# The last sums of an attention and expert layer: from two engines by batch to VectorE alone in five pieces, with loads from two queues

## Chip, cores and metric

The kernel runs on one core of a Trainium2 chip. The metric is the device time of one execution in microseconds (us); the median of several executions counts.

## The reference, cut to what matters

The input has 4 batches of 512 tokens with 128 features. A layer norm, attention with 16 heads and a residual come first. Then each token goes to two of eight experts, and what the two return, weighted, is multiplied by a gate per batch and added to the token. The changed part computes the last two lines.

```python
x = x + ga * attn(h, Wq, Wk, Wv, Wo)
h = layernorm(x) * (1 + cb) + sb
...
for e in range(N_EXPERTS):
    tok, slot = jnp.nonzero(top_ids == e, size=CAPACITY, fill_value=(N, 0))
    w = probs_pad[tok, slot][:, None]
    xin = x_pad[tok]
    ...
    out = out.at[tok].add(y * w)
x = x + gb * out[:N].reshape(Bq, Tq, D)
```

## The kernel before, in words

Tokens lie in tiles of 128: 4 batches (B) of 4 tiles (TB), 16 tiles in all. Attention takes most of the time, and its order is written out by hand over five engines. Tokens are then scattered by expert into `slot_rows` in DRAM, loaded back in four pieces (line 515), and go through the experts. The result of an expert, weighted, lies in `y_sb` (line 1294), and GpSimd scatters it, 128 rows at a time in 16 indirect transfers, into `choice_rows` in DRAM (line 697). That buffer has two halves: row n of the first is what the first expert returned for token n, row n of the second is from the second expert.

When all 16 scatters have landed (`s_back`, line 517), SP issues eight loads of 256 KB from it into `y12`, for each batch the first and the second half (line 521), each batch on a semaphore of its own, `s_y[b]`. The sums are made by `combine` (line 391): three operations on some tiles of a batch, each waiting for the one before. Line 398 adds the two halves into `ysum`, line 400 multiplies by the gate of the batch, `mod_row`, line 402 adds the residual `x_sb`. VectorE does batch 0, batch 2 and tiles 1 to 3 of batch 3, in this order (DVE_SHARE, line 389); GpSimd does batch 1 and tile 0 of batch 3 (POOL_SHARE, line 388) behind its last scatter. When all four tiles of a batch are done (`fin_ok[b]`), SP issues its store of 256 KB (line 525), batch by batch in order, and at the end waits for all four stores (line 527). ScalarE has nothing to do behind the gate of the last expert (line 853), and TensorE nothing behind its last product.

In the profile several names go by the buffer they lie in: `y12` is shown as `qk`, `ysum` as `sq`, `y_sb` as `qk_rest`, the gates of the experts as `xn`. DVE is VectorE, ACT is ScalarE, POOL is GpSimd, and SPq and ACTq are the queues from which SP and ScalarE issue transfers.

Of the kernel before, what the change touches and what calls it, by code (L numbers as in the profile page):

```python
# [24 lines left out]
ALU = mybir.AluOpType  # L25
# [3 lines left out]
P = 128  # L29
# [11 lines left out]
def adaln_moe_program(nc, x, wq, wk, wv, wo, router_w, router_b, w_up, v_gate, w_out, c, wmod, out):  # L41
    B, S, E = x.shape
    H, D = 16, 8
    NE, _, FH = w_up.shape
    N = B * S
    CAP = 256
    assert E == P and H * D == E and S % P == 0 and FH % P == 0 and CAP % P == 0
    TB = S // P
# [5 lines left out]
    SC = SLOTS // P  # L54
# [25 lines left out]
    out_v = out.rearrange("b (t p) e -> p (b t) e", p=P)  # L80
# [4 lines left out]
    choice_rows = nc.dram_tensor("choice_rows", (2 * N, E), F32, kind="Internal").ap()  # L85

    with ExitStack() as ctx:
        def sb(name, shape, dt=F32):
            return ctx.enter_context(nc.sbuf_tensor(name, list(shape), dt))

        def sem(name):
            return ctx.enter_context(nc.semaphore(name))
# [25 lines left out]
        mod_row = sb("mod_row", [P, B, 4, E])  # L118
# [4 lines left out]
        x_sb = sb("x_sb", [P, NT, E])  # L123
# [55 lines left out]
        def room(buf, letters):  # L179
            return buf.rearrange(f"p {' '.join(letters)} -> p ({' '.join(letters)})")  # L180
# [11 lines left out]
        y12 = room(qk[:, :, :, :], "bws").rearrange("p (k t e) -> p k t e", k=2, e=E)  # L192
# [3 lines left out]
        sq_room = room(sq[:, :, :, :], "iws")  # L196
# [2 lines left out]
        zeros = sq_room[:, 0:FILL]  # L199
        NEMPTY = 2  # L200
        empty_rows = xn_room[:, 0:SC // NEMPTY * ROW].rearrange("p (k r) -> p k r", r=ROW)
        ysum = sq_room[:, 0:S * B].rearrange("p (b t e) -> p b t e", b=B, e=E)
        hT_room = room(hT[:, :, :], "is")
        xT = hT_room[:, 0:2 * CAP].rearrange("p (i s) -> p i s", i=2)
        second = sb("second", [P, SC])
# [75 lines left out]
        def work_bank(kind, job):  # L281

            b, n, _, _, bank = job
            if b == B - 1:
                return bank
            return front_bank(kind, n) if kind in ("wo", "logit", "place") else back_bank(kind, n)


        s_x = [sem(f"s_x{b}") for b in range(B)]
        s_c, s_wmod, s_wv, s_wo, s_rw, s_ew = (  # L290
            sem(n) for n in ("s_c", "s_wmod", "s_wv", "s_wo", "s_rw", "s_ew"))
# [5 lines left out]
        s_scat = [sem(f"s_scat{i}") for i in range(2)]  # L297
        s_xs = [sem(f"s_xs{i}") for i in range(PIECES)]
        s_back = sem("s_back")
        s_y = [sem(f"s_y{b}") for b in range(B)]  # L300
        s_out = [sem(f"s_out{b}") for b in range(B)]
        dve_step, pool_step = sem("dve_step"), sem("pool_step")
        wide_ok = sem("wide_ok")
        ident_ok, consts_ok, sums_ok, stack_clear, empty_ok, vop_clear, tok_ok, idx_ok = (
# [32 lines left out]
        slot_t, slot_ok, up_mm, gate_mm, gate_ok, hid_ok, dn_mm, dn_ok = (  # L337
            sem(n) for n in ("slot_t", "slot_ok", "up_mm", "gate_mm", "gate_ok", "hid_ok", "dn_mm", "dn_ok"))
        second_ok, wpart_ok, slotw_ok = (sem(n) for n in ("second_ok", "wpart_ok", "slotw_ok"))
        ysum_ok, ysum_pool = sem("ysum_ok"), sem("ysum_pool")  # L340
        fin_ok = [sem(f"fin_ok{b}") for b in range(B)]

        def front_read(turn):

# [37 lines left out]
        def columns(job, kind, width):  # L382

            _, _, t0, t1, _ = job
            return ps[:, work_bank(kind, job), t0 * width:t1 * width]


        POOL_SHARE = ((1, (0, TB)), (B - 1, (0, 1)))
        DVE_SHARE = ((0, (0, TB)),) + tuple((b, (0, TB)) for b in range(2, B - 1)) + ((B - 1, (1, TB)),)

        def combine(eng, ops, n, b, t0, t1):


            tiles = slice(b * TB + t0, b * TB + t1)
            step = ysum_ok if ops is nc.vector else ysum_pool
            y = ysum[:, b, t0:t1, :]
            eng.wait_ge(s_y[b], 32)
            ops.tensor_tensor(y, y12[:, 0, tiles, :], y12[:, 1, tiles, :], ALU.add).then_inc(step, 1)  # L398
            eng.wait_ge(step, 2 * n + 1)
            ops.tensor_tensor(y, y, mod_row[:, b, 3:4, :].broadcast_to([P, t1 - t0, E]), ALU.mult).then_inc(step, 1)  # L400
            eng.wait_ge(step, 2 * n + 2)
            ops.tensor_tensor(y, y, x_sb[:, tiles, :], ALU.add).then_inc(fin_ok[b], t1 - t0)

        block = ctx.enter_context(nc.Block())

# [2 lines left out]
        def _(sp):  # L408
# [106 lines left out]
                sp.dma_start(xs[:, chunks, :], slot_rows.rearrange("(k p) r -> p k r", p=P)[:, chunks, :]  # L515
                             ).then_inc(s_xs[i], 16)
            sp.wait_ge(s_back, 16 * SC)
            cr = choice_rows.rearrange("(k t p) e -> p k t e", k=2, p=P)
            for b in range(B):
                for k in range(2):  # L520
                    sp.dma_start(y12[:, k, b * TB:(b + 1) * TB, :], cr[:, k, b * TB:(b + 1) * TB, :]
                                 ).then_inc(s_y[b], 16)
            for b in range(B):
                sp.wait_ge(fin_ok[b], TB)
                sp.dma_start(out_v[:, b * TB:(b + 1) * TB, :], ysum[:, b, :, :]).then_inc(s_out[b], 16)
            for b in range(B):
                sp.wait_ge(s_out[b], 16)


        @block.gpsimd  # L530
        def _(pool):
# [161 lines left out]
            for e in range(NE):  # L693
                pool.wait_ge(slotw_ok, e // EP + 1)
                pool.wait_ge(dn_ok, e + 1)
                for k in range(e * CC, (e + 1) * CC):
                    nc.gpsimd.indirect_dma_start(  # L697
                        out=choice_rows, out_offset=bass.IndirectOffsetOnAxis(ap=back[:, k:k + 1], axis=0),
                        in_=y_sb[:, k, :], in_offset=None, bounds_check=2 * N - 1, oob_is_err=False).then_inc(s_back, 16)
            for n, (b, tiles) in enumerate(POOL_SHARE):  # L700
                combine(pool, nc.gpsimd, n, b, *tiles)


        @block.scalar
        def _(act):
# [106 lines left out]
            for b in range(B):  # L812
                for g in range(G):
                    u = b * G + g
                    for t in range(TB):
                        now = g * TB + t
                        for r, h in enumerate(KEY_ORDER):
                            n = (u * TB + t) * HU + r
# [26 lines left out]
            for e in range(NE):  # L845
                act.wait_ge(slot_t, e + 1)
                if e >= 2:
                    act.wait_ge(up_mm, e - 1)
                nc.scalar.activation(xT[:, e % 2, :], ps[:, e % 2, 0:CAP], ACT.Copy).then_inc(slot_ok, 1)  # L849
                act.wait_ge(gate_mm, e + 1)  # L850
                if e >= 2:
                    act.wait_ge(hid_ok, e - 1)
                nc.scalar.activation(gate[:, e % 2, :], ps[:, 4 + e % 2, :], ACT.Silu).then_inc(gate_ok, 1)  # L853


        @block.vector
        def _(dve):
# [360 lines left out]
            for b in range(B):  # L1218
                for now in range(G * TB):
                    s = b * G * TB + now  # L1220
                    for r in range(HU):
                        n = s * HU + r + LEAD
# [55 lines left out]
            for e in range(NE + 1):  # L1278
# [10 lines left out]
                if e >= 1:  # L1289
# [3 lines left out]
                    cs = slice(d * CC, (d + 1) * CC)  # L1293
                    nc.vector.tensor_tensor(y_sb[:, cs, :], ps[:, 6 + d % 2, 0:CC * E].rearrange("p (k e) -> p k e", e=E),
                                            slot_w[:, cs, None].broadcast_to([P, CC, E]), ALU.mult).then_inc(dn_ok, 1)
            for n, (b, tiles) in enumerate(DVE_SHARE):
                combine(dve, nc.vector, n, b, *tiles)


        @block.tensor  # L1300
# [361 lines left out]
```

## Time and profile before

| What | us |
|---|---|
| Median of 3 runs | 313.09 |
| The three runs | 313.04, 313.09, 315.11 |
| The profiled execution: its own time | 313.36 |
| Its span, from the first to the last instruction | 311.3 |
| VectorE busy | 237.6 (76%) |
| GpSimd busy | 134.3 (43%) |
| ScalarE busy | 177.7 (57%) |

The times in rows of the trace count from the start of the span. A row of the timeline gives start, duration, engine, line, operation, tile written and tiles read. A share of an engine is an average over the whole span and tells little about the last 20 us: there only two engines and the transfers work.

### The profile page before, as it was taken

To read this page: it belongs to the slowest core of one execution; us is meant where nothing else is said; L and a number is where in the kernel's file an instruction comes from. 1 tells how busy PE (TensorE), PEld (TensorE's weight loads), DVE (VectorE), ACT (ScalarE), POOL (GpSimd) and SP (SyncE) were. 2 spreads that over 40 slices of the span, in tenths; PEclk is the share of its full clock that TensorE was granted. 3 is DMA by queue.
4 is the path that set the end of the run, shared out by engine and by line. 5 is a ranking of instruction groups with operands and counts; after the bars stand their busy time and mean duration, and the time that the engine had idled before them with its cause. 6 is when DMAs were issued, how large, how long until landed. Compare 5 with 4: busy or idle time off the path is not lost.

```text
span 311.3 us, 5182 instructions
## 1 busy us (share of the span) xinstructions
PE 255.0 (82%) x1622; PEld 111.3 (36%) x1622; DVE 237.6 (76%) x632; ACT 177.7 (57%) x355; POOL 134.3 (43%) x157
## 2 busy tenths in 40 slices
PE   6768796988897998999998999998989697999000
PEld 6333241121221232322332322232317597899000
DVE  4977798999999999999999999999323530345045
ACT  2453344788787779678779687778892220322000
POOL 7224756998005723005513004604027763167434
PEclk9598799899999999999999999999999989999755
DMA  7254200168611351012454263400000003211193
GB/s 206 66 177 147 83 0 1 36 197 319 214 53 58 100 189 59 1 58 83 142 179 122 71 192 88 152 0 1 4 3 21 4 15 81 61 51 42 42 295 105
DMA packets 30026, 28.93 MB, mean 93 GB/s; under 512 B 4975, under 2 KB 24878, under 8 KB 29744
## 3 DMA queue, kind: packets, MB, share of 16 engines
q1 hardware_dynamic: 27792, 26.16, 26.5%
q0 software_dynamic: 1536, 2.05, 2.0%
q10 hardware_dynamic: 672, 0.40, 0.4%
q8 instruction: 13, 0.21, 0.3%
q14 instruction: 13, 0.11, 0.1%
HBM read 15.12 MB, written 14.52 MB: 95 GB/s over the span
## 4 chain that ended last, share of the span: by engine, by line
DVE 43%; PE 27%; issue 9%; POOL 8%; DMA 6%; ACT 5%; SPq 1%; POOLq 0%; ACTq 0%; DVEq 0%
DVE neg_max L976 29%; PE ps L1444 7%; PE ps L1432 6%; POOL choice_rows L697 4%; POOL slot_rows L660 3%; ACT probs L822 3%; PE ps L1421 3%; DVE xn L911 2%; DVE max_pair L988 2%; PE ps L1342 2%; PE ps L1363 2%; DMA qk<-choice_rows 2%; PE ps L1326 1%; PE ps L1629 1%; PE ps L1493 1%
## 5 line engine op out<-in xcount | busy, mean ns | idle before, releaser
L976 DVE TENSOR_REDUCE neg_max<-ps 128x1 f32<-128x512 f32 x256 | 158.8, 679 | 3.6 <-PE ps L1421 3.1
L822 ACT ACTIVATE probs<-ps 128x512 f32<-128x512 f32 x256 | 136.9, 602 | 37.7 <-PE ps L1432 37.2
L1432 PE MATMUL ps<-q_op,k_op 56*128 56x512 bf16 x256 | 78.3, 385 | 11.2 <-ACT probs L822 7.2
L1421 PE MATMUL ps<-k_op,q_op 54*128 54x512 bf16 x256 | 82.7, 390 | 3.3 <-DVE neg_max L976 2.7
L1444 PE MATMUL ps<-probs,v_op 128*32 128x512 f32 x512 | 69.0, 611 | 2.1 <-ACT probs L822 2.1
L660 POOL DMA_INDIRECT slot_rows<-routed,dest x32 | 31.7, 991 | 43.0 <-DVE dest L1147 34.5
L1432 PEld LDWEIGHTS ps<-q_op,k_op 56*128 56x128 bf16 x256 | 18.8, 94 | 87.1 <-ACT probs L822 74.3
L1421 PEld LDWEIGHTS ps<-k_op,q_op 54*128 54x128 bf16 x256 | 19.7, 93 | 28.6 <-DVE neg_max L976 25.0
L1373 PE MATMUL ps<-ident 128*128 128x128 f32 x191 | 26.3, 300 | 3.1 <-POOL ident L534 1.6
L557 POOL COPY v_op<-v_raw 128x128 f32<-128x128 f32 x16 | 4.5, 291 | 53.6 <-PE ps L1444 47.9
L1373 PEld LDWEIGHTS ps<-ident 128*128 128x128 f32 x191 | 24.5, 156 | 4.1 <-issue 2.5
L697 POOL DMA_INDIRECT choice_rows<-qk_rest,back x16 | 15.5, 971 | 17.4 <-DVE slot_w L1276 12.5
L1444 PEld LDWEIGHTS ps<-probs,v_op 128*32 128x32 f32 x512 | 10.1, 108 | 18.8 <-issue 11.6
L1629 PE MATMUL ps<-hT,qk_part 128*128 128x256 f32 x64 | 15.3, 383 | 0.3 <-ACT hT L849 0.3
L1286 DVE TENSOR_TENSOR xn<-ps,xn 128x512 f32<-128x512 f32 x8 | 5.5, 692 | 11.1 <-PE ps L1629 11.1
L853 ACT ACTIVATE xn<-ps 128x512 f32<-128x512 f32 x8 | 4.8, 597 | 14.0 <-PE ps L1629 14.0
L1629 PEld LDWEIGHTS ps<-hT,qk_part 128*128 128x128 f32 x64 | 11.5, 190 | 1.8 <-ACT hT L849 0.5
L398 DVE TENSOR_TENSOR sq<-qk 128x512 f32<-128x512 f32 (+1 forms) x3 | 2.7, 902 | 11.5 <-DMA qk<-choice_rows 11.5
L849 ACT ACTIVATE hT<-ps 128x256 f32<-128x256 f32 x8 | 3.0, 379 | 12.8 <-PE ps L1616 12.8
L625 POOL TENSOR_SCALAR minus_mean<-mv 128x4 f32<-128x4 f32 (+1 forms) x5 | 1.1, 229 | 19.6 <-DVE var_eps L1036 19.5
L735 ACT ACTIVATE sq<-ps 128x512 f32<-128x512 f32 x8 | 4.8, 599 | 8.4 <-PE ps L1342 8.4
L542 POOL TENSOR_TENSOR rstd<-var_eps,root 128x4 f32<-128x4 f32 x4 | 4.1, 1029 | 12.3 <-DVE var_eps L868 12.3
(171 smaller groups left out, 312.1 us busy)
## 6 DMA issues: line engine op xcount, KB each, us to landing
q_op<-q_stack SPq DMA_DIRECT2D x32, 108.0 KB
k_op<-k_stack SPq DMA_DIRECT2D x32, 108.0 KB
choice_rows<-sq SPq DMA_DIRECT2D x2, 1024.0 KB, 7.4
qk<-choice_rows SPq DMA_DIRECT2D x8, 256.0 KB, 4.4
q_stack<-qk_part SPq DMA_DIRECT2D x4, 384.0 KB, 2.5
k_stack<-qk_part SPq DMA_DIRECT2D x4, 384.0 KB, 2.5
slot_rows<-xn SPq DMA_DIRECT2D x2, 528.0 KB, 3.7
probs<-slot_rows SPq DMA_DIRECT2D x4, 264.0 KB, 3.6
```

Source lines behind the costliest of these rows:

```text
L660: nc.gpsimd.indirect_dma_start(out=slot_rows, out_offset=bass.IndirectOffsetOnAxis(ap=dest[:, b % 2, j:j + 1], axis=0), in_=routed[:, b % ...
L697: nc.gpsimd.indirect_dma_start(out=choice_rows, out_offset=bass.IndirectOffsetOnAxis(ap=back[:, k:k + 1], axis=0), in_=y_sb[:, k, :], in_o ...
L822: nc.scalar.activation(probs[:, t % 2, h, :], ps[:, back_bank("key", n), :], ACT.Exp).then_inc(exp_ok, 1)
L911: last = nc.vector.tensor_scalar(xn[:, t, :], x_sb[:, t, :], mv[:, t, 0:1], rstd[:, t:t + 1], ALU.subtract, ALU.mult)
L976: nc.vector.tensor_reduce(out=neg_max[:, n // QT % 2, col:col + 1], in_=ps[:, front_bank("query", n), :], axis=AX.X, op=ALU.max, negate=Tr ...
L988: nc.vector.tensor_tensor(low, whole, high, ALU.subtract).then_inc(mlo_ok, 1)
L1342: mm(ps[:, bank, :], w[:, :], hT[:, b % 2, :], start=True, stop=True).then_inc(done, 1)
L1373: nc.tensor.transpose(ps[:, bank, 0:P], ident[:, :], ident[:, :])
L1421: mm(ps[:, front_bank("query", n), :], q_op[rows, u % G, h % HS, t * P:(t + 1) * P], k_op[rows, u % G, h % HS, :], start=True, stop=True). ...
L1432: mm(ps[:, back_bank("key", n), :], k_op[rows, g, h % HS, t * P:(t + 1) * P], q_op[rows, g, h % HS, :], start=True, stop=True).then_inc(ke ...
L1444: last = mm(ps[32 * h:32 * h + 32, PV_BANK, :], v_op[:, g, t, h, :], probs[:, t % 2, h, :], start=(t == 0 and u % 2 == 0), stop=(t == TB - ...
L1629: last = mm(ps[:, bank + e % 2, f * CAP:(f + 1) * CAP], w[:, e, f * P:(f + 1) * P], xT[:, e % 2, :], start=True, stop=True)
```

## The change

The sums are cut into five pieces that don't follow the batches: tiles 0 to 3, 4 to 7, 8 to 10, 11 to 13, 14 and 15. VectorE makes all of them. For each piece SP loads the first half of `choice_rows`, and ScalarE, which now waits for `s_back` too, loads the second half. Where a piece spans two batches (the fourth), the multiply is two instructions. Each piece is stored by SP when its third operation is done. GpSimd's part and `combine` are gone.

```diff
+        FINAL = ((0, 4), (4, 8), (8, 11), (11, 14), (14, 16))
+        choice_v = choice_rows.rearrange("(k t p) e -> p k t e", k=2, p=P)
...
-        POOL_SHARE = ((1, (0, TB)), (B - 1, (0, 1)))
-        DVE_SHARE = ((0, (0, TB)),) + tuple((b, (0, TB)) for b in range(2, B - 1)) + ((B - 1, (1, TB)),)
-
-        def combine(eng, ops, n, b, t0, t1):
...
             sp.wait_ge(s_back, 16 * SC)
-            cr = choice_rows.rearrange("(k t p) e -> p k t e", k=2, p=P)
-            for b in range(B):
-                for k in range(2):
-                    sp.dma_start(y12[:, k, b * TB:(b + 1) * TB, :], cr[:, k, b * TB:(b + 1) * TB, :]
-                                 ).then_inc(s_y[b], 16)
-            for b in range(B):
-                sp.wait_ge(fin_ok[b], TB)
-                sp.dma_start(out_v[:, b * TB:(b + 1) * TB, :], ysum[:, b, :, :]).then_inc(s_out[b], 16)
-            for b in range(B):
-                sp.wait_ge(s_out[b], 16)
+            for i, (t0, t1) in enumerate(FINAL):
+                sp.dma_start(y12[:, 0, t0:t1, :], choice_v[:, 0, t0:t1, :]).then_inc(s_y[i], 16)
+            for i, (t0, t1) in enumerate(FINAL):
+                sp.wait_ge(fin_ok[i], 1)
+                sp.dma_start(out_v[:, t0:t1, :], ysum[:, t0:t1, :]).then_inc(s_out[i], 16)
+            for i in range(len(FINAL)):
+                sp.wait_ge(s_out[i], 16)
...
-            for n, (b, tiles) in enumerate(POOL_SHARE):
-                combine(pool, nc.gpsimd, n, b, *tiles)
...
                 nc.scalar.activation(gate[:, e % 2, :], ps[:, 4 + e % 2, :], ACT.Silu).then_inc(gate_ok, 1)
+            act.wait_ge(s_back, 16 * SC)
+            for i, (t0, t1) in enumerate(FINAL):
+                act.dma_start(y12[:, 1, t0:t1, :], choice_v[:, 1, t0:t1, :]).then_inc(s_y[i], 16)
...
-            for n, (b, tiles) in enumerate(DVE_SHARE):
-                combine(dve, nc.vector, n, b, *tiles)
+            def both(i):
+
+                t0, t1 = FINAL[i]
+                dve.wait_ge(s_y[i], 32)
+                nc.vector.tensor_tensor(ysum[:, t0:t1, :], y12[:, 0, t0:t1, :], y12[:, 1, t0:t1, :], ALU.add).then_inc(both_ok, 1)
+
+            def gated(i):
+
+                for b in range(B):
+                    t0, t1 = max(FINAL[i][0], b * TB), min(FINAL[i][1], (b + 1) * TB)
+                    if t0 < t1:
+                        last = nc.vector.tensor_tensor(ysum[:, t0:t1, :], ysum[:, t0:t1, :],
+                                                       mod_row[:, b, 3:4, :].broadcast_to([P, t1 - t0, E]), ALU.mult)
+                last.then_inc(gated_ok, 1)
+
+            for i, (t0, t1) in enumerate(FINAL):
+                both(i)
+                dve.wait_ge(both_ok, i + 1)
+                gated(i)
+                dve.wait_ge(gated_ok, i + 1)
+                nc.vector.tensor_tensor(ysum[:, t0:t1, :], ysum[:, t0:t1, :], x_sb[:, t0:t1, :], ALU.add).then_inc(fin_ok[i], 1)
```

## Rows read from the trace of the kernel before

**Rows 1.** Chain that ended last, from 290 us: start, us, engine or transfer, line

```profile
292.09 2.26 DMA choice_rows<-qk_rest,back
...
294.36 0.36 SPq L521
...
294.76 0.51 SPq L521
...
297.34 4.90 DMA qk<-choice_rows
```

**Rows 2.** Stretches: length, busy time by engine, clock, DMA share, GB/s

```profile
295.30:295.80 0.50, 0.00 (x0) 0.00 (x0) 0.00 (x0) 0.00 (x0) 0.00 (x0) 0.50 0.31 79
295.80:296.30 0.50, 0.00 (x0) 0.00 (x0) 0.00 (x0) 0.00 (x0) 0.00 (x0) 0.50 0.95 285
296.30:297.00 0.70, 0.00 (x0) 0.00 (x0) 0.00 (x0) 0.00 (x0) 0.00 (x0) 0.50 1.09 320
297.00:298.00 1.00, 0.00 (x0) 0.00 (x0) 0.03 (x1) 0.00 (x0) 0.00 (x0) 0.50 0.97 292
...
309.00:309.90 0.90, 0.00 (x0) 0.00 (x0) 0.00 (x0) 0.00 (x0) 0.00 (x0) 0.50 0.95 288
```

**Rows 3.** Timeline from 284 us to the end: start, us, engine, line

```profile
285.25 0.60 ACT L853 ACTIVATE xn<-ps 128x512 f32<-128x512 f32 x1 [1.75 <-PE ps L1629]
...
297.97 0.69 DVE L398 TENSOR_TENSOR sq<-qk 128x512 f32<-128x512 f32 x1 [9.44 <-DMA qk<-choice_rows]
298.69 0.69 DVE L400 TENSOR_TENSOR sq<-sq,mod_row 128x512 f32<-128x512 f32 x1
299.49 0.69 DVE L402 TENSOR_TENSOR sq<-sq,x_sb 128x512 f32<-128x512 f32 x1
300.21 8.32 SPq L525 DMA_DIRECT2D out<-sq  x4
300.34 1.26 POOL L398 TENSOR_TENSOR sq<-qk 128x512 f32<-128x512 f32 x1 [7.28 <-DMA qk<-choice_rows]
301.67 1.26 POOL L400 TENSOR_TENSOR sq<-sq,mod_row 128x512 f32<-128x512 f32 x1
302.27 1.21 DVE L398 TENSOR_TENSOR sq<-qk 128x512 f32<-128x512 f32 x1 [2.09 <-DMA qk<-choice_rows]
303.08 1.52 POOL L402 TENSOR_TENSOR sq<-sq,x_sb 128x512 f32<-128x512 f32 x1
303.52 1.64 DVE L400 TENSOR_TENSOR sq<-sq,mod_row 128x512 f32<-128x512 f32 x1
...
307.57 0.56 DVE L402 TENSOR_TENSOR sq<-sq,x_sb 128x384 f32<-128x384 f32 x1
```

**Rows 4.** Line 521, its first and its last load: start, time from issue to landing

```profile
L521 SPq DMA_DIRECT2D qk<-choice_rows x1: 360/360/360, 294.4 to 294.4; - x1
DMA to landing us min/median/max: 2.8/2.8/2.8
...
L521 SPq DMA_DIRECT2D qk<-choice_rows x1: 749/749/749, 298.8 to 298.8; - x1
DMA to landing us min/median/max: 5.0/5.0/5.0
```

**Rows 5.** Line 525, its last store

```profile
L525 SPq DMA_DIRECT2D out<-sq x1: 372/372/372, 308.2 to 308.2; - x1
DMA to landing us min/median/max: 2.2/2.2/2.2
```

**Rows 6.** The page: span

```profile
span 311.3 us, 5182 instructions
```

**Rows 7.** Waits of SP's queue from 299 us: total, times, longest

```profile
SPq L525 <- POOL sq L402: 3.9, 1, 3.9
```

**Rows 8.** The kernel's start: line 410's first load, and ScalarE's load beside it

```profile
L410 SPq DMA_DIRECT2D x_sb<-in_L_attn_x x1: 439/439/439, 0.8 to 0.8; - x1
DMA to landing us min/median/max: 3.5/3.5/3.5
...
wmod_sb<-in_L_wmod ACTq DMA_DIRECT2D x1, 384.0 KB, 4.5
```

**Rows 9.** Line 1294 on VectorE, from 284 us: busy us, mean ns

```profile
L1294 DVE TENSOR_TENSOR qk_rest<-ps,slot_w 128x256 f32<-128x256 f32 x3 | 1.3, 425 | 1.0 <-PE ps L1639 0.7
```

More of the change, by code:

```diff
@@ L201, in adaln_moe_program @@
         empty_rows = xn_room[:, 0:SC // NEMPTY * ROW].rearrange("p (k r) -> p k r", r=ROW)
-        ysum = sq_room[:, 0:S * B].rearrange("p (b t e) -> p b t e", b=B, e=E)
+        ysum = sq_room[:, 0:S * B].rearrange("p (t e) -> p t e", e=E)
         hT_room = room(hT[:, :, :], "is")
@@ L299, in adaln_moe_program @@
         s_back = sem("s_back")
-        s_y = [sem(f"s_y{b}") for b in range(B)]
-        s_out = [sem(f"s_out{b}") for b in range(B)]
+        s_y = [sem(f"s_y{i}") for i in range(len(FINAL))]
+        s_out = [sem(f"s_out{i}") for i in range(len(FINAL))]
         dve_step, pool_step = sem("dve_step"), sem("pool_step")
@@ L339, in adaln_moe_program @@
         second_ok, wpart_ok, slotw_ok = (sem(n) for n in ("second_ok", "wpart_ok", "slotw_ok"))
-        ysum_ok, ysum_pool = sem("ysum_ok"), sem("ysum_pool")
-        fin_ok = [sem(f"fin_ok{b}") for b in range(B)]
+        both_ok, gated_ok = sem("both_ok"), sem("gated_ok")
+        fin_ok = [sem(f"fin_ok{i}") for i in range(len(FINAL))]
         def front_read(turn):
@@ L385, in columns @@
             return ps[:, work_bank(kind, job), t0 * width:t1 * width]
-        POOL_SHARE = ((1, (0, TB)), (B - 1, (0, 1)))
-        DVE_SHARE = ((0, (0, TB)),) + tuple((b, (0, TB)) for b in range(2, B - 1)) + ((B - 1, (1, TB)),)
-        def combine(eng, ops, n, b, t0, t1):
[L394 to L402, printed above, removed]
         block = ctx.enter_context(nc.Block())
```

## Prediction

> **What bounds the kernel now.** I read the timeline of the last 27 us first, then the chain that ended last, then the landings of single transfers. From 294 us on nothing but the last sums runs. The chain [rows 1] goes from the landing of the last scattered rows (292.09 + 2.26 = 294.35) to SP's issue of eight loads of 256 KB, through one of them to VectorE, and through VectorE's sums to the last store. The reader is to see four things there.
>
> First, the loads are late, not long: SP issues the first at 294.36 and the second at 294.76 [rows 1]. No byte moves until 295.3, then the DMA engines are 31% busy for half a microsecond and 95% after it [rows 2]. VectorE's first sum, which needs both, starts at 297.97 [rows 3]. So the pair lands at 297.96, and the first transfer alone, 2.8 us after its issue, at 297.16 [rows 4]. The second pair lets GpSimd start at 300.34, the third VectorE at 302.27 [rows 3].
>
> Second, VectorE does its first four tiles in 2.21 us (297.97 to 299.49 + 0.69 = 300.18): three operations of 0.69 and 0.14 of gaps. Then it idles until 302.27.
>
> Third, from there it works beside GpSimd, and the same operations take 1.21 and 1.64 us. The timeline shows why: the one of 302.27 ends at 303.48, 0.55 behind the end of GpSimd's multiply (301.67 + 1.26 = 302.93), and the one of 303.52 ends at 305.16, 0.56 behind GpSimd's add (303.08 + 1.52 = 304.60). It finishes its input only once GpSimd's instruction is through. Loads are no such brake: the first sums ran at 0.69 with the DMA engines 97% busy (297 to 298) [rows 2, 3].
>
> Fourth, the end: VectorE is done at 307.57 + 0.56 = 308.13, the last store of 256 KB is issued at 308.16 and lands 2.2 us later [rows 5], at 310.36, and the span ends at 311.3 [rows 6], 0.94 behind it. The store of batch 1 meanwhile had waited 3.9 us for GpSimd [rows 7], but no later store hung on that.
>
> **The change, part by part.** It touches nothing ahead of 294.36. All that follows is one sum: start of the first sum + VectorE's work + last store + tail.
>
> *Loads.* SP issues five loads instead of eight, ScalarE the other five. ScalarE's last operation ends at 285.25 + 0.60 = 285.85 [rows 3], and nothing is behind its new wait but these issues, so the wait costs nobody anything; SP's wait is the old one. Both queues see the last scatter at 294.35. The second half of the first piece is then issued at 294.36 instead of 294.76, 0.40 earlier. The trace shows no two 256 KB loads of these rows started together, so I bound it: not before 297.16, where the first load lands now with the next behind it, and, if nothing is gained, 297.96. A row against a gain: at the start of the kernel, where ScalarE issues a 384 KB load and one of 4-byte elements beside it, SP's first load of 256 KB took 3.5 us [rows 8], which would be 297.86 here. I take the issue time saved, because in that first half microsecond the engines stand two thirds idle: 297.96 - 0.40 = 297.56. VectorE starts at 297.58, as it does now about 0.01 to 0.02 behind the landing.
>
> *VectorE's work.* It now has all 16 tiles, GpSimd none. From the rows: an operation on 4 tiles 0.69, on 3 tiles 0.56 (the last one, with GpSimd done) [rows 3]; on 2 tiles 0.43, from a multiply of the same width whose one source is PSUM [rows 9]; that is 0.13 a tile, so 0.30 for one (an estimate from these three). Pieces one and two: 2.21 each. Piece three: 3 x 0.56 + 0.14 = 1.82. Piece four spans two batches, so its multiply is two instructions, of 1 and 2 tiles: 0.56 + 0.30 + 0.43 + 0.56 + 0.14 = 1.99. Piece five: 3 x 0.43 + 0.14 = 1.43. Together 9.66. Its own eleven tiles undisturbed would be 2.21 + 2.21 + 1.82 = 6.24, so GpSimd's five put 3.4 more on the path. Two things pay for them: the idle time from 300.18 to 302.27 (2.1), and the brake on the seven tiles behind it, which take 308.13 - 302.27 = 5.86 instead of 2.21 + 1.82 = 4.03 (1.8). If GpSimd's instructions were no brake, the operations of 302.27 and 303.52 would have been slow for another reason and would stay so: + 1.5.
>
> *Later pieces.* VectorE is through piece one at 299.79. The second pair lands at 300.3 now; earlier by the same 0.40 it is there at 299.9, so I add a wait of 0.1. Piece three needs 1.44 MB landed by 302.1; now 1.57 MB are there at 302.24, of which 0.13 MB at 292 GB/s is 0.4 us, so it is in time with about 0.3 to spare (less what store one takes). The last load now lands at 298.8 + 5.0 = 303.8 [rows 4], and piece five is due at 305.9. Store one leaves at 299.8 instead of 300.21 and shares the engines with the last loads, as now.
>
> *Last store and tail.* The last store carries 2 tiles instead of 4. Of the 2.2 us, the bytes flow for some 0.9 (309.0 to 309.9, at 288 GB/s) [rows 2]; half of that is 0.45, so between 1.75 and 2.2, and I take 1.8. Five stores instead of four cost nothing: each goes out while VectorE is at the next piece, and only the last is on the path. The tail of 0.94 stays; a few semaphores more change nothing that I can price.
>
> *Sum.* 297.58 + 0.1 + 9.66 = 307.34; 0.03 to the issue, 1.8 to the landing, 0.94: span 310.11, against 311.3, so 1.2 us less. The profiled execution took 313.36 for a span of 311.3, 0.27 more than the median of 313.09. Its own time becomes 312.2, the median 311.9: 0.4%, which a measurement of this kernel (about 1%) can't tell from nothing.
>
> **Rivals.** In each, end = start of the first sum + 12.43 + waits, with 12.43 = 9.66 + 0.03 + 1.8 + 0.94.
>
> *The engines, not the issues, set the loads.* From 295.8 on the 16 engines are 95% busy [rows 2]; a second queue can't make them faster, and only the first half microsecond speaks for a gain. Then piece two still lands at 300.3 however early piece one is there, VectorE starts it at 300.3, and 7.45 for four pieces and 2.77 for store and tail give 310.5: 0.8 less, 312.3. The Trainium skill, DMA: Bandwidth & Descriptors, section "Issuing engines are not separate DMA queues", has the rule: transfers started by different engines run on the same 16 DMA engines and interleave, and starting them from several saves only the sequencer's time to issue. The trace bears it out in the 95%; it also leaves the 0.40 of issue time, which is why this is a rival and not my forecast.
>
> *VectorE alone is the bound.* Two queues fill the engines from the first byte, piece one lands at 297.16 and piece two before 299.4, with no wait: 297.18 + 12.43 = 309.6, 1.7 less, 311.4. For it: the 31% of 295.3 to 295.8. Against it: the 3.5 us of the kernel's start.
>
> *Slower: the landings bunch.* With two rings open, the second piece's packets go beside the first's, and piece one is complete only when most of piece two has moved. For it: when the first load landed now (0.26 MB, at 297.16), the stretches [rows 2] add up to 0.45 MB moved, so the transfers behind it already take part. Whole bunching means 1.05 MB: 0.41 MB by 297.0, the rest at 292 GB/s until 299.2, and 0.55 from the last byte to the landing (the first pair's 0.52 MB had moved at 297.4 and landed at 297.96). The first sum then starts at 299.8, end 312.2, 0.9 more than now: 314.0. It decides the sign from a first sum later than 311.3 - 12.43 = 298.87 on. Against it: landings so far came in the order of issue, 0.8 us apart for the first two.
>
> *The change doesn't do what it says:* if the brake on VectorE's sums were not GpSimd, the end is 311.6, 0.3 more, 313.4. The two operations that end a constant 0.55 behind a GpSimd instruction speak against it.
>
> **How the numbers follow.** My forecast (297.58) has 0.48; engines set the loads 0.22; VectorE alone 0.15; bunching 0.11; no brake removed 0.04. The predicted time is the first's, 311.9. The range must hold 311.4 to 312.3, and the runs of before scatter by 0.3 (313.04 to 313.36, one at 315.11 aside); below, an early first landing with a gap or two less between operations reaches 310.9; above, partial bunching up to an end a little later than now, 313.4. Beyond it lies most of the bunching case. All cases named end within 1% (309.96 to 316.2), so the chances for a change over 1% are what I allow for something unseen, 0.03 either way.
>
> **What would show it.** Right: the first sum at 297.4 to 297.7; each operation on VectorE at 0.69, 0.56, 0.43, none over 0.8; no idle stretch of VectorE over 0.3 us between the first sum and the last; GpSimd silent after 293.1; last store issued at about 307.4 and landing 1.8 later; span near 310.1. Wrong: a first sum after 298 (the second queue gave nothing, or worse), idle time of VectorE ahead of the third to fifth piece (loads or stores set the pace), operations over 1 us with GpSimd silent, or a last store that takes 2.2 with half the bytes.

## The result, and the profile after

| | before | changed |
|---|---|---|
| Median of 20 executions, us | 313.18 | 311.38 |
| Range of the 20 | 311.03 to 320.63 | 306.95 to 318.03 |
| Profiled execution, span | 311.3 | 309.0 |
| Last stretch: SP's first issue of the last loads to the end of the span | 16.94 | 15.13 |

The ratio of the two kernels is 0.9897, with an interval of 0.986 to 0.9933: about 1% faster, where 0.4% was forecast. The two medians differ by 1.80 (0.6%). The ratio leaves out executions over 1.5% above the fastest of the same kernel, which takes away nine of the changed kernel's 20 (fastest 306.95) and four of those of before (fastest 311.03), and the profiles of one_queue, beside_gpsimd and aligned_two below are of executions left out like this. The change touches only the last stretch, and that is 1.81 shorter. So the result is read from the stretch: executions of one kernel scatter by more than all of its parts.

The timeline of the changed kernel from 282 us on:

```profile
293.87 2.80 SPq L506 DMA_DIRECT2D qk<-choice_rows  x5
293.88 2.89 ACTq L838 DMA_DIRECT2D qk<-choice_rows  x5
297.91 0.69 DVE L1285 TENSOR_TENSOR sq<-qk 128x512 f32<-128x512 f32 x1 [9.88 <-DMA qk<-choice_rows]
298.64 0.69 DVE L1292 TENSOR_TENSOR sq<-sq,mod_row 128x512 f32<-128x512 f32 x1
299.36 0.69 DVE L1301 TENSOR_TENSOR sq<-sq,x_sb 128x512 f32<-128x512 f32 x1
299.97 0.69 DVE L1285 TENSOR_TENSOR sq<-qk 128x512 f32<-128x512 f32 x1
...
304.27 0.63 DVE L1292 TENSOR_TENSOR sq<-sq,mod_row 128x128 f32<-128x128 f32 x2
...
306.32 0.42 DVE L1301 TENSOR_TENSOR sq<-sq,x_sb 128x256 f32<-128x256 f32 x1
```

These rows answer to [rows 3]. The first sum starts 4.04 after the issue (297.91 - 293.87); before it was 3.61 (297.97 - 294.36). From there VectorE works without a pause until 306.74, 8.83 in all against 10.16 before (297.97 to 308.13), and no operation takes more than 0.69 where two took 1.21 and 1.64. The next piece begins 0.08 before the last operation ends (299.97 against 299.36 + 0.69), and the third operation stands 0.03 behind the second, where it stood 0.11 behind in the first piece of before.

Stretches of the changed kernel, with columns as in [rows 2]:

```profile
294.80:295.30 0.50, 0.00 (x0) 0.00 (x0) 0.00 (x0) 0.00 (x0) 0.00 (x0) 0.50 0.59 113
295.30:295.80 0.50, 0.00 (x0) 0.00 (x0) 0.00 (x0) 0.00 (x0) 0.00 (x0) 0.50 0.75 132
295.80:296.50 0.70, 0.00 (x0) 0.00 (x0) 0.00 (x0) 0.00 (x0) 0.00 (x0) 0.50 1.05 287
296.50:297.50 1.00, 0.00 (x0) 0.00 (x0) 0.00 (x0) 0.00 (x0) 0.00 (x0) 0.50 1.15 344
...
298.50:299.50 1.00, 0.00 (x0) 0.00 (x0) 0.93 (x3) 0.00 (x0) 0.00 (x0) 0.50 1.15 344
```

The first half microsecond of data moves at 113 GB/s instead of 79, the second at 132 instead of 285. Over both together the loads begin slower with two queues. The transfers by queue (packets, MB, share), from 1.0 to 2.0 us behind the issue, show it again. Before (295.36 to 296.36), where SP issues all loads:

```profile
q1 hardware_dynamic: 396, 0.20, 70.0%
```

and changed (294.87 to 295.87):

```profile
q1 hardware_dynamic: 274, 0.14, 72.9%
q10 hardware_dynamic: 5, 0.00, 0.8%
```

Queue 1 is SP's (in the kernel before all of these loads are in it), queue 10 ScalarE's. ScalarE's load is issued within 0.01 of SP's, but its packets begin only at the end of this microsecond, and SP's queue alone moves less than it did before. Later the changed kernel's loads run at 344 GB/s, where those of before had 281 to 303 (297 to 301 us). The last store, issued at 306.77, carries half the bytes:

```profile
L509 SPq DMA_DIRECT2D out<-sq x1: 372/372/372, 306.8 to 306.8; - x1
DMA to landing us min/median/max: 1.8/1.8/1.8
```

It lands 1.8 later, as taken from [rows 5], at about 308.55, and the span ends 0.4 to 0.5 behind that instead of 0.94 (times to landing are given to 0.1). The instructions that end the program, which the profile puts on line 87, say why: each engine has a DRAIN there, and in both kernels the span ends some 0.2 behind the last of them to be through. Before, type with count, duration and start:

```profile
L87 POOLq DRAIN  x1: 4705/4705/4705, 306.4 to 306.4; - x1
...
L87 SPq DRAIN  x1: 13/13/13, 310.6 to 310.6; - x1
...
L87 SPq EVENT_SEMAPHORE  x1: 17/17/17, 311.2 to 311.2; - x1
```

and changed:

```profile
L87 POOLq DRAIN  x1: 7402/7402/7402, 289.2 to 289.2; - x1
...
L87 SPq DRAIN  x1: 13/13/13, 308.8 to 308.8; - x1
...
L87 SPq EVENT_SEMAPHORE  x1: 17/17/17, 309.0 to 309.0; - x1
```

GpSimd's drain ends at 306.4 + 4.7 = 311.1 in the kernel before. SP had been ready since 310.6; the program ended with GpSimd. GpSimd's last operation had ended at 307.05 (the waits of SP's stores show nothing of this), so its drain is through 4.0 later. In the changed kernel GpSimd's last scatter ends at 292.56 and its drain at 296.6, again 4.0 later, and nobody waits.

### The profile page after: what moved, and what is told of

Same layout as the page of the kernel before. It is cut to its first block, busy times and chain, and to the rows that moved or that the text cites. A ratio compares the mean times of both kernels' runs of the same rounds, so it can differ in the third digit from the quotient of the medians.

```text
span 309.0 us, 5182 instructions
## 1 busy us (share of the span) xinstructions
PE 254.6 (82%) x1622; PEld 111.0 (36%) x1622; DVE 237.2 (77%) x639; ACT 177.7 (57%) x355; POOL 128.0 (41%) x151
## 3 DMA queue, kind: packets, MB, share of 16 engines
HBM read 15.12 MB, written 14.52 MB: 96 GB/s over the span
## 4 chain that ended last, share of the span: by engine, by line
PE 39%; DVE 31%; issue 9%; POOL 8%; ACT 7%; DMA 5%; POOLq 1%; SPq 0%; ACTq 0%
DVE neg_max L961 17%; PE ps L1448 12%; PE ps L1436 10%; ACT probs L804 5%; PE ps L1425 4%; POOL choice_rows L681 4%; POOL slot_rows L644 3%; DVE xn L896 2%; PE ps L1346 2%; PE ps L1367 2%; DVE max_pair L973 1%; PE ps L1330 1%; DMA qk<-choice_rows 1%; PE ps L1633 1%; DMA x_sb<-in_L_attn_x 1%
## 5 line engine op out<-in xcount | busy, mean ns | idle before, releaser
L1436 PE MATMUL ps<-q_op,k_op 56*128 56x512 bf16 x256 | 79.1, 391 | 10.9 <-ACT probs L804 7.9
L1285 DVE TENSOR_TENSOR sq<-qk 128x512 f32<-128x512 f32 (+2 forms) x5 | 2.9, 580 | 9.9 <-DMA qk<-choice_rows 9.9
```

Of the source, the lines that this page charges most:

```text
L1436: mm(ps[:, back_bank("key", n), :], k_op[rows, g, h % HS, t * P:(t + 1) * P], q_op[rows, g, h % HS, :], start=True, stop=True).then_inc(ke ...
```

## The experiments

Eleven kernels, each read by the same stretch, from SP's first issue of the last loads to the end of the span, and by its parts: the first sum (start, after the issue), VectorE's part (start of the first sum to the end of the last), and what lies behind. Span ends are known to 0.05, and each row is one profile of one execution. VectorE's part and what lies behind repeat well: 8.82 to 8.83 in three kernels with the same pieces and nothing beside them (changed, late_gpsimd, one_semaphore), and 2.25 to 2.32 wherever the last store has 2 tiles and GpSimd has stopped early. The first sum scatters: 3.90 to 4.36 in the five kernels whose loads are those of the changed one. So a difference of a few tenths that lies in the first sum is not read as an effect.

| Kernel | first sum | VectorE | behind | stretch | median, beside that of before |
|---|---|---|---|---|---|
| before | 3.61 | 10.16 | 3.17 | 16.94 | |
| changed | 4.04 | 8.83 | 2.26 | 15.13 | 311.38, 313.18 |
| no_gpsimd | 3.55 | 9.04 | 2.72 | 15.31 | 310.88, 313.64 |
| late_gpsimd | 4.09 | 8.82 | 4.41 | 17.32 | 313.34, 313.64 |
| beside_gpsimd | 4.36 | 11.77 | 2.28 | 18.41 | 314.44, 313.12 |
| two_queues_only | 3.90 | 9.87 | 3.14 | 16.91 | 313.56, 313.12 |
| one_queue | 3.62 | 9.18 | 2.32 | 15.12 | 311.93, 313.64 |
| four_pieces | 4.19 | 8.30 | 2.72 | 15.21 | 311.65, 313.64 |
| inc_by_four | 3.93 | 9.17 | 2.30 | 15.40 | 309.41 (two executions), 313.68 |
| one_semaphore | 3.90 | 8.82 | 2.25 | 14.97 | 311.25, 313.12 |
| small_first | 2.70 | 10.01 | 2.25 | 14.96 | 311.17, 313.12 |
| aligned_one | 2.72 | 10.18 | 2.30 | 15.20 | 311.51, 313.68 |
| aligned_two | 2.85 | 10.71 | 2.25 | 15.81 | 312.88, 313.68 |

**GpSimd's share alone.** The kernel before, with GpSimd's tiles given to VectorE:

```diff
-        POOL_SHARE = ((1, (0, TB)), (B - 1, (0, 1)))
-        DVE_SHARE = ((0, (0, TB)),) + tuple((b, (0, TB)) for b in range(2, B - 1)) + ((B - 1, (1, TB)),)
+        POOL_SHARE = ()
+        DVE_SHARE = tuple((b, (0, TB)) for b in range(B))
```

> The kernel before with GpSimd's share given to VectorE and nothing else: four pieces by batch, loads from SP alone. Theory (GpSimd leaving is the whole gain, by its brake on VectorE and by its drain at the end, 4.06 after its last instruction): first sum at 3.6, four pieces in 8.5 to 8.9, last store 2.2 and 0.45 behind it, last stretch 15.0 to 15.3 against 16.94. Rival (the pieces and the second queue bring it): the five tiles more on VectorE are paid for by nothing, 16.5 to 17.5.

15.31, within 0.01 of the theory's range: 1.63 of the 1.81 come from GpSimd's leaving, with loads and pieces as they were. VectorE does five tiles more in 1.1 less, and what lies behind shrinks by 0.45 with a last store of the same size. VectorE's part, 9.04, is above the 8.5 to 8.9 expected, as it waits 0.36 for the second pair of loads. The ratio of whole executions is 0.9914 (0.988 to 0.9948).

**GpSimd at the end, off VectorE's way.** The changed kernel and one small memset, whose output nobody reads:

```diff
+            pool.wait_ge(fin_ok[len(FINAL) - 1], 1)
+            nc.gpsimd.memset(gap[:, :], 0.0)
```

> The changed kernel with one small memset on GpSimd of a buffer that is no longer read, behind VectorE's last sum. Theory: the program ends only when GpSimd's drain is through, 4.06 after its last instruction; the memset runs at 13.0 after SP's first issue, the drain ends at 17.1, and the last stretch is 17.3 instead of 15.13. Rival: the drain is just idle time that ends with the other engines, and the stretch stays 15.1 to 15.3.

17.32, as the theory had it. First from its timeline, then from its line 87:

```profile
307.06 0.10 POOL L685 MEMSET gap<- 128x4 f32 x1 [14.29 <-DVE sq L1303]
```

```profile
L87 POOLq DRAIN  x1: 4123/4123/4123, 307.0 to 307.0; - x1
L87 SPq DRAIN  x1: 13/13/13, 309.1 to 309.1; - x1
L87 SPq EVENT_SEMAPHORE  x1: 17/17/17, 311.3 to 311.3; - x1
```

An instruction of 0.10 costs 2.2: SP is done at 309.1, and the program ends at 311.3, when GpSimd's drain is through. The wait of SP on the end of the program, 0.2 in the changed kernel, is 2.3 here; in the kernel before it was 0.6.

**GpSimd beside VectorE, done in time.** Three operations of 4 tiles on buffers that nobody reads any more:

```diff
+            v2 = v_raw[:, 2, :, :]
+            pool.wait_ge(s_y[1], 32)
+            link(nc.gpsimd.tensor_tensor(v2, v_raw[:, 0, :, :], v_raw[:, 1, :, :], ALU.add))
+            link(nc.gpsimd.tensor_tensor(v2, v2, mod_row[:, 1, 3:4, :].broadcast_to([P, TB, E]), ALU.mult))
+            nc.gpsimd.tensor_tensor(v2, v2, x_sb[:, 4:8, :], ALU.add)
```

> The changed kernel, with three operations of 4 tiles on GpSimd on buffers that nothing reads any more, started when piece two has landed. Their drain ends at about 13.9 after SP's first issue, before the end. Theory (an instruction of GpSimd holds back VectorE's of two inputs until it is through): VectorE's operations that fall beside them end 0.4 to 0.6 behind a GpSimd instruction, take up to 1.6, and the last stretch grows from 15.13 to 16.4 to 17.0. Rival (the slow operations of the kernel before came from the transfers under way or from waiting for data): VectorE stays at 0.69, 0.56, 0.42 and the stretch at 15.1 to 15.3.

The direction is the theory's; the size is beyond its range, 18.41. Its timeline:

```profile
303.27 1.74 POOL L686 TENSOR_TENSOR v_raw<-v_raw 128x512 f32<-128x512 f32 x1 [7.19 <-DMA qk<-choice_rows]
303.81 1.75 DVE L1290 TENSOR_TENSOR sq<-qk 128x512 f32<-128x512 f32 x1
...
305.09 1.59 POOL L687 TENSOR_TENSOR v_raw<-v_raw,mod_row 128x512 f32<-128x512 f32 x1
305.59 1.63 DVE L1297 TENSOR_TENSOR sq<-sq,mod_row 128x512 f32<-128x512 f32 x1
306.76 1.59 POOL L688 TENSOR_TENSOR v_raw<-v_raw,x_sb 128x512 f32<-128x512 f32 x1
307.26 1.64 DVE L1306 TENSOR_TENSOR sq<-sq,x_sb 128x512 f32<-128x512 f32 x1
308.82 0.54 DVE L1290 TENSOR_TENSOR sq<-qk 128x384 f32<-128x384 f32 x1
```

Each of VectorE's three operations ends 0.54 to 0.55 behind one of GpSimd (305.56 behind 305.01, 307.22 behind 306.68, 308.90 behind 308.35), and they take 1.63 to 1.75 instead of 0.69. All three were hit, one behind the other, so the cost in VectorE's part is 2.9, not the 1.3 to 1.9 expected; the rest of the 3.28 is a first sum 0.32 later. The Trainium skill, SBUF — State Buffer, section "SBUF: two separate sides", says that VectorE and GpSimd share a pair of SBUF ports as an exclusive lock: an operation with two inputs in SBUF against a GpSimd operation that reads SBUF waits for the whole other instruction. The constant 0.55 agrees with it.

**The second queue alone.** The kernel before, each batch's second half loaded from ScalarE's queue:

```diff
-                for k in range(2):
-                    sp.dma_start(y12[:, k, b * TB:(b + 1) * TB, :], cr[:, k, b * TB:(b + 1) * TB, :]
-                                 ).then_inc(s_y[b], 16)
+                sp.dma_start(y12[:, 0, b * TB:(b + 1) * TB, :], cr[:, 0, b * TB:(b + 1) * TB, :]
+                             ).then_inc(s_y[b], 16)
...
+            act.wait_ge(s_back, 16 * SC)
+            cr1 = choice_rows.rearrange("(k t p) e -> p k t e", k=2, p=P)
+            for b in range(B):
+                act.dma_start(y12[:, 1, b * TB:(b + 1) * TB, :], cr1[:, 1, b * TB:(b + 1) * TB, :]
+                              ).then_inc(s_y[b], 16)
```

> The kernel before, with the second half of each batch loaded from ScalarE's queue and nothing else: GpSimd keeps its five tiles. Measure as before: the last stretch, from SP's first issue of these loads to the end of the span (before 16.94, changed 15.13). Theory: GpSimd's work and the drain behind it set the end, so loads from two queues give at most the 0.3 by which GpSimd's first load lands earlier: 16.5 to 17.0, the drain ending last. Rival: the two queues feed VectorE and GpSimd in time and most of the gain is here too: 15.1 to 15.6.

16.91: nothing, and the ratio of whole executions is 1.0045 (1.0 to 1.0091). The first sum comes later, at 3.90.

**The second queue taken away.** The changed kernel with SP issuing all ten loads:

```diff
             for i, (t0, t1) in enumerate(FINAL):
-                sp.dma_start(y12[:, 0, t0:t1, :], choice_v[:, 0, t0:t1, :]).then_inc(s_y[i], 16)
+                for k in range(2):
+                    sp.dma_start(y12[:, k, t0:t1, :], choice_v[:, k, t0:t1, :]).then_inc(s_y[i], 16)
...
-            act.wait_ge(s_back, 16 * SC)
-            for i, (t0, t1) in enumerate(FINAL):
-                act.dma_start(y12[:, 1, t0:t1, :], choice_v[:, 1, t0:t1, :]).then_inc(s_y[i], 16)
```

> The changed kernel with all ten loads issued by SP, both halves of a piece in turn. Measure: the last stretch, from SP's first issue of these loads to the end of the span (before 16.94, changed 15.13), and in it the start of the first sum (before 3.61 after the issue, changed 4.04). Theory: two queues let the first two pieces share the engines, so one queue brings the first sum back to 3.6, VectorE's work stays 8.8 without waits, and the stretch is 14.7. Rival: the second queue is what lets the loads land in time; then VectorE waits ahead of piece two or three and the stretch is 15.3 or more.

15.12: the first sum is back at 3.62, as the theory said, and a wait ahead of piece two takes it away again (0.28 in its row of the timeline, and the overlap of 0.08), so the stretch is that of the changed kernel, and neither the theory nor the rival holds in full:

```profile
307.72 0.69 DVE L1283 TENSOR_TENSOR sq<-qk 128x512 f32<-128x512 f32 x1 [0.28 <-DMA qk<-choice_rows]
```

**Pieces.** `FINAL = ((0, 4), (4, 8), (8, 12), (12, 16))`:

> The changed kernel with four pieces of 4 tiles. Theory: each piece costs VectorE about 0.48 of fixed time, so four take 8.3 instead of 8.8, and the last store of 4 tiles lands in 2.2 instead of 1.8: the last stretch is 15.0 against 15.13. Rival: the cut into five matters, a last store of twice the bytes on the path costs more than a piece: 15.5 or more.

15.21, between the theory and the rival: one piece less saves VectorE 0.53 and a last store of 4 tiles costs 0.46 behind it, both as the theory had them, and the first sum came 0.15 later. Five pieces against four is a draw.

**The gap ahead of each third operation.** Two kernels: one semaphore for both steps, and a third operation that raises its semaphore by four.

```diff
-                last.then_inc(gated_ok, 1)
+                last.then_inc(both_ok, 1)
...
-                dve.wait_ge(both_ok, i + 1)
+                dve.wait_ge(both_ok, 2 * i + 1)
                 gated(i)
-                dve.wait_ge(gated_ok, i + 1)
+                dve.wait_ge(both_ok, 2 * i + 2)
```

> The changed kernel with one semaphore for the add and the multiply of VectorE instead of two. Theory: waiting twice in a row on the same semaphore is what put the gap of 0.11 ahead of each third operation in the kernel before (0.03 in the changed one): five gaps grow by 0.08, the last stretch from 15.13 to 15.5. Rival: the gap came from something else, such as GpSimd at work, and nothing moves: 15.1.

The rival holds: the gaps stay at 0.03, the stretch is 14.97.

```diff
-                sp.wait_ge(fin_ok[i], 1)
+                sp.wait_ge(fin_ok[i], 4)
...
-                nc.vector.tensor_tensor(ysum[:, t0:t1, :], ysum[:, t0:t1, :], x_sb[:, t0:t1, :], ALU.add).then_inc(fin_ok[i], 1)
+                nc.vector.tensor_tensor(ysum[:, t0:t1, :], ysum[:, t0:t1, :], x_sb[:, t0:t1, :], ALU.add).then_inc(fin_ok[i], 4)
```

> The changed kernel, where VectorE's third operation of a piece raises its semaphore by 4 instead of 1 (and SP waits for 4). Theory: an operation that raises a semaphore by more than one has its wait as an instruction of its own ahead of it, which is the gap of 0.11 in the kernel before: five gaps grow from 0.03 to 0.11, and the stretch from 15.13 to 15.5. Rival: the gap has another cause, and the gaps stay at 0.03.

Here the gap is back: five instructions of their own stand at the wait, and VectorE's part grows by 0.34, to 9.17.

```profile
L1300 DVEq EVENT_SEMAPHORE  x5: 21/21/21, 299.0 to 306.2; - x5
```

The kernel before has such instructions at the same wait (line 401): three on VectorE, whose third operations raise their semaphores by four, four and three, and one on GpSimd for its piece of four tiles, but none for its piece of one tile, which raises by one. The whole executions of inc_by_four say nothing: there are two, with the lowest median of the table beside a longer stretch.

**An earlier start.** Three cuts with a first piece of 2 tiles: 2, 4, 4, 4, 2 from one queue; 2, 2, 4, 4, 2, 2 from one and from two.

> All loads from SP and the pieces cut into 2, 4, 4, 4 and 2 tiles. Theory: VectorE is never idle for long once it has begun, so the stretch is the start of its first sum plus 8.8 plus 2.3; two loads of half the size land at 3.2 instead of 3.6 after the first issue, a wait of 0.3 ahead of piece two: 14.6. Rival: loads set the pace and piece two comes no earlier than 5: the stretch stays at 15.1.

> The same six pieces with all loads from SP. Theory: first sum at 2.7 as with the 2, 4, 4, 4, 2 cut on one queue, then a wait of 0.5 to 0.7 ahead of the third piece, which can't be landed before 5.9: 14.8 to 15.0. Rival: without the split multiplies nothing waits and the stretch is 14.3.

> The changed kernel, two queues, with pieces of 2, 2, 4, 4, 2 and 2 tiles, none of which spans two batches. Measure: the last stretch from SP's first issue of these loads to the end of the span (changed 15.13). Theory: the stretch is the first sum plus VectorE's work (9.3 by 1.30 for 2 tiles and 2.06 for 4) plus waits plus 2.26; with halves of 128 KB on two queues the first sum starts at about 3.1, waits stay under 0.3: 14.6 to 14.9. Rival: with two queues the first landing doesn't come earlier than 3.9, whatever its size, and the sixth piece costs 0.45: 15.5.

The first sum does come at 2.70 to 2.85, earlier than the 3.2 and 3.1 expected for small_first and aligned_two, but the time goes again into waits: 0.69 and 0.18 in small_first, 0.88 ahead of the third piece in aligned_one, 1.41 ahead of it in aligned_two. All three missed their theories. small_first (14.96, theory 14.6) is nearer its rival; aligned_one (15.20) lies beyond both its numbers, and so does aligned_two (15.81):

```profile
304.04 0.69 DVE L1285 TENSOR_TENSOR sq<-qk 128x512 f32<-128x512 f32 x1 [1.41 <-DMA qk<-choice_rows]
```

small_first also splits three multiplies instead of one. 14.96 is the best stretch with 14.97 of one_semaphore, and neither can be told from 15.13. No version clearly beats the changed kernel.

## Why the prediction was right or wrong

The sign and the main cause were right, the size was not: 1.2 forecast for the stretch, 1.81 in it. Three terms of the sum failed, partly against each other. The loads were taken 0.82 too early. VectorE's work with its wait was taken 0.93 too long, and the tail about 0.5 too long; these two are why the gain was larger than forecast. That the miss is no larger is luck: the first error hid more than half of the other two.

*The start.* "I take the issue time saved" was the step that failed. The forecast put the first sum 3.22 behind the issue, and it came at 4.04, later than without the change. All six other kernels with two queues and pieces of 4 tiles in front have it at 3.90 to 4.36; the three with one queue (before included) have 3.55 to 3.62. The engines stood idle in the first half microsecond, but a second queue doesn't use them for the first piece: 0.14 MB moved in the first microsecond of data, where one queue moved 0.20. ScalarE's queue begins only at its end, and SP's moves less than it did alone. In two_queues_only and four_pieces that queue has no packet in the first 0.75 us of data either. What I had as a rival, that the landings bunch, happened in part, though short of the 4.51 (298.87 - 294.36) from which it would have decided the sign: 0.55 before the first pair landed, the changed kernel's stretches add up to 0.62 MB, of which the first piece is 0.52, so some 0.10 MB of later pieces had gone ahead, 0.3 us at 344 GB/s (an estimate). Why ScalarE's queue begins so late, and SP's is slow meanwhile, stays open.

*VectorE's work.* GpSimd's brake was read rightly: it is gone, and beside_gpsimd brings it back. Idle time and brake paid for the five tiles, as the prediction said. But 9.66 for the work and 0.1 for a wait were 0.93 too much. The operations themselves were as taken (0.69, 0.56, 0.42), but for the split multiply (0.63 instead of 0.73). The gaps weren't: carrying "three operations of 0.69 and 0.14 of gaps" over to every piece was the failed step here. The 0.14 a piece, read off the first piece of before, became 0.07 between operations, less 0.08 of overlap with the next piece. A piece of 4 tiles takes 2.06, not 2.21. Of the difference, 0.34 is the third operation's gap, which went because `fin_ok` now rises by one, an edit that I hadn't priced at all. Another 0.3 are the four overlaps (4 times 0.08), which the timeline of before shows once, where VectorE goes from one batch to the next without a wait:

```profile
305.26 0.76 DVE L402 TENSOR_TENSOR sq<-sq,x_sb 128x512 f32<-128x512 f32 x1
...
305.94 0.80 DVE L398 TENSOR_TENSOR sq<-qk 128x384 f32<-128x384 f32 x1
```

The wait ahead of piece two wasn't there: its loads landed 5.6 behind the first issue, about as forecast (299.9 - 294.36), but piece one, begun late, was done only at 6.2.

*Last store and tail.* The landing of 1.8 was right. "The tail of 0.94 stays" was the other failed step: half of it (0.45 in no_gpsimd) was GpSimd's drain. The price of a GpSimd instruction near the end was in line 87 of the trace of before, and SP's waits show it in one row only: 0.6 at the end of the program. late_gpsimd gives that price alone.

*The later pieces and the second queue.* They move nothing on balance. With one queue the first sum is 0.4 earlier and then waits; with two it is later and doesn't wait. The rule of the Trainium skill cited in the prediction, that a second queue saves only issue time, matches the balance (15.12 and 15.13). It doesn't match the rates once the loads are under way: 340 to 348 GB/s with two queues (changed, four_pieces, two_queues_only), 251 to 327 with one (before, no_gpsimd, one_queue). Here the measurement decides: two queues moved more in these kernels, and it came too late to matter. With first pieces of 2 tiles even that is not shown: aligned_two, with two queues, has 243 to 334 (299 to 304 us).

*The range.* The median of 311.38 lies in the range of 310.9 to 313.4; by the ratio it would be 309.9 (0.9897 of 313.09), below it. The range was set by the cases named and by a scatter of 0.3 read from three executions and the profiled one. Twenty executions of the kernel before run from 311.03 to 320.63. In the spans of all the profiles, SP's first issue of the last loads lies between 292.24 and 301.68, and nothing ahead of it was edited. Why two executions of the changed kernel were below 308 stays open.

## What to carry to other kernels

Look at what each engine does at the end of a program, not only at the last store: on GpSimd a late instruction of any size may set the end by its drain, about 4 us. Sharing elementwise work of two SBUF inputs between VectorE and GpSimd can cost VectorE more than it takes off it; count the operations that would meet. When loads and sums limit one stage alike, an earlier start turns into waits (one_queue and the three cuts with a small first piece), and fewer pieces into a longer last store (four_pieces): here six of seven cuts and queue layouts lie between 14.96 and 15.31, and the seventh, six pieces on two queues, at 15.81.

## What the runs showed of the hardware

GpSimd's drain at the end of the program was through 4.0 us after its last instruction, whether that was a memset of 0.10 (late_gpsimd), an operation on one tile (before) or a scatter (changed).

An operation of VectorE that raises a semaphore by four had its wait as an instruction of its own and began 0.07 later than one that raises it by one (inc_by_four against changed: 0.34 over five).

An operation of VectorE with two inputs in SBUF, 0.69 by itself, took 1.63 to 1.75 beside operations of GpSimd and ended 0.54 to 0.55 behind them (beside_gpsimd).

With loads of 256 KB started on two queues at once, the first sum came 0.3 to 0.8 later than with one queue (3.90 to 4.36 against 3.55 to 3.62 behind the issue), and ScalarE's queue moved no packet in the first 0.75 us after SP's had begun (changed, two_queues_only, four_pieces). The rate afterwards was higher (340 to 348 against 251 to 327 GB/s).
